# The last third of a GRU gate chain, one unit of the layer further on

### Which function is being tuned?

```python
h = jnp.maximum(_layernorm(x, axis=-1), 0.0)
x = x + L0(h, adj, ...)          # the layer of this change
h = jnp.maximum(_layernorm(x, axis=-1), 0.0)
x = x + L1(h, adj, ...)          # attention over adj.T; then L2 and L3

def L0(states, adj, W_msg, b_msg, W_ih, W_hh, b_ih, b_hh):
    agg = adj @ states
    msg = relu(agg @ W_msg.T + b_msg)
    gi, gh = msg @ W_ih.T + b_ih, states @ W_hh.T + b_hh
    i_r, i_z, i_n = jnp.split(gi, 3, axis=-1)
    h_r, h_z, h_n = jnp.split(gh, 3, axis=-1)
    r, z = sigmoid(i_r + h_r), sigmoid(i_z + h_z)
    n = tanh(i_n + r * h_n)
    return (1.0 - z) * n + z * states
```

### What was edited?

For the tails that run in the loop of the first layer, six steps stand one unit later. Those of the last group stay, and so do `h_t` and `proj`.

```diff
@@ GRU_AT
-            "npre": (12, 13), "n": (14, 14), "mix": (15, 15), "mixed": (16, 16), "to_nodes": (19, 13), "x_new": (20, 19),
-            "keep_x": (21, 20), "stats": (21, 19), "norm": (24, 21), "hT": (27, 18), "h_t": (28, 24), "proj": (30, 21),
+            "npre": (12, 13), "n": (14, 14), "mix": (15, 15), "mixed": (16, 16), "to_nodes": (20, 13), "x_new": (21, 19),
+            "keep_x": (22, 20), "stats": (22, 19), "norm": (25, 21), "hT": (28, 18), "h_t": (28, 24), "proj": (30, 21),
```

### What did one profiled run look like?

The page is one execution under the profiler, slowest core; times in us unless marked ns, Lnnn a source line. Parts: engine busy times, 40 slices in busy tenths (PEclk is TensorE's granted clock), DMA queues, the critical chain, the costliest instruction groups (busy, mean ns, idle before and its releaser), DMA issues.

```text
span 1240.2 us, 19203 instructions
## 1 busy us (share of the span) xinstructions
PE 1179.3 (95%) x5452; PEld 712.7 (57%) x5452; DVE 875.8 (71%) x1686; ACT 774.9 (62%) x1668; POOL 459.9 (37%) x397
## 2 busy tenths in 40 slices
PE   5999999999999899999999999999998899999995
PEld 4777777777777333333333346666665556565653
DVE  5665656656656899888899845667766677777774
ACT  5866676667666655766656344556655667676763
POOL 4644445434445456555656731222222200000000
PEclk9999999999999999999999999999999899999998
DMA  9999999999999667667676658888888577777771
GB/s 323 316 355 340 347 335 351 345 353 347 339 352 339 225 201 241 223 210 237 210 229 216 224 203 305 294 306 304 305 293 290 177 248 261 261 254 265 258 268 51
DMA packets 115557, 341.06 MB, mean 275 GB/s; under 512 B 7728, under 2 KB 17200, under 8 KB 99120
## 3 DMA queue, kind: packets, MB, share of 16 engines
q1 hardware_dynamic: 108672, 337.67, 79.1%
q10 hardware_dynamic: 6832, 2.76, 0.8%
HBM read 271.19 MB, written 69.21 MB: 274 GB/s over the span
## 4 chain that ended last, share of the span: by engine, by line
PE 39%; issue 22%; ACT 1%; POOL 1%; DVE 1%; POOLq 1%; DMA 0%; DVEq 0%; ACTq 0%
PE acc_ps L482 17%; PE t_ps L435 8%; PE t_ps L490 5%; PE t_ps L459 2%; PE t_ps L460 2%; PE t_ps L464 2%; PE e L322 1%; PE t_ps L441 1%; PE e L383 1%; POOLq L1161 0%; ACT split_hi_t L706 0%; PE e L390 0%; DMA ring<-kept 0%; POOL sc L1194 0%; ACT junk L623 0%
## 5 line engine op out<-in xcount | busy, mean ns | idle before, releaser
L1041 DVE TENSOR_TENSOR split_lo_t<-ring,split_hi_t 128x1024 fp32r<-128x1024 f32 (+1 forms) x128 | 229.6, 1796 | 122.5 <-PE t_ps L464 95.0
L1092 DVE TENSOR_TENSOR t_lo<-t_ps,t_hi 128x512 fp32r<-128x512 f32 x256 | 171.9, 687 | 144.3 <-ACT t_hi L778 144.0
L706 ACT ACTIVATE split_hi_t<-ring 128x1024 fp32r<-128x1024 f32 (+1 forms) x128 | 190.1, 1486 | 126.7 <-DMA ring<-kept 126.4
L482 PE MATMUL acc_ps<-att_p,nat_a 128*128 128x512 f32 x512 | 239.2, 605 | 2.7 <-POOL att_p L1250 1.6
L1217 POOL TENSOR_TENSOR t_out<-t_hi,t_lo 128x512 f32<-128x512 f32 x128 | 166.8, 1305 | 198.3 <-DVE t_lo L1092 190.7
L1250 POOL TENSOR_TENSOR att_p<-att_w,ring 128x512 f32<-128x512 f32 x128 | 163.1, 1290 | 120.7 <-PE acc_ps L482 54.5
L482 PEld LDWEIGHTS acc_ps<-att_p,nat_a 128*128 128x128 f32 x512 | 91.2, 189 | 143.4 <-issue 111.1
L778 ACT ACTIVATE t_hi<-t_ps 128x512 fp32r<-128x512 f32 x256 | 149.1, 601 | 36.2 <-PE t_ps L519 33.7
L1083 DVE SCALAR_TENSOR_TENSOR att_w<-t_ps,exp_ms,ring 128x512 f32<-128x512 f32 x252 | 171.7, 739 | 0.0
L519 PE MATMUL t_ps<-ident,ring 128*128 128x128 f32 x1024 | 156.9, 278 | 7.8 <-DMA ring<-in_adj_dram 7.8
L519 PEld LDWEIGHTS t_ps<-ident,ring 128*128 128x128 f32 x1024 | 130.8, 144 | 43.7 <-issue 8.8
(11 more groups left out here) (175 smaller groups left out, 1704.7 us busy)
## 6 DMA issues: line engine op xcount, KB each, us to landing
ring<-in_adj_dram SPq DMA_DIRECT2D x128, 1024.0 KB, 6.2
ring<-kept SPq DMA_DIRECT2D x128, 1024.0 KB, 4.8
kept<-t_out SPq DMA_DIRECT2D x128, 512.0 KB, 8.0
x_all<-in_x_dram SPq DMA_DIRECT2D x8, 256.0 KB, 8.8
out_dram<-x_new ACTq DMA_DIRECT2D x8, 256.0 KB, 5.3
w_nat<-in_L_gnn_W_ih_dram ACTq DMA_DIRECT2D x1, 192.0 KB, 4.5
w_nat<-in_L_gnn_W_hh_dram ACTq DMA_DIRECT2D x1, 192.0 KB, 6.3
w_nat<-in_L_gnn_W_msg_dram ACTq DMA_DIRECT2D x1, 64.0 KB, 2.7
```

Of the source, the lines that this page charges most:

```text
L482: nc.tensor.matmul(acc_ps[:, :], nat_a[:, jb, :], att_p[:, jb % PBUFS, :], start=jb == 0, stop=jb == BLOCKS - 1).then_inc(att_mm, 1)
L706: nc.scalar.activation(split_hi_t[:, k % 4, 0:SPLIT[p], :], ring[:, k % SLOTS, B - SPLIT[p]:B, :], ACT.Copy).then_inc(split_hi, 1)
L1041: nc.vector.tensor_tensor(split_lo_slot(p, k), ring[:, k % SLOTS, B - SPLIT[p]:B, :], split_hi_t[:, k % 4, 0:SPLIT[p], :].bitcast(F32), AL ...
L1092: nc.vector.tensor_tensor(t_lo[:, jb % LAG, :], t_ps[jb % LAG][:, :], t_hi[:, jb % LAG, :].bitcast(F32), ALU.subtract).then_inc(lo_ready, 1)
```

### What were the times without the change?

| what | value |
|---|---|
| time, median of 3 | 1241.67 us (1241.48 to 1242.34) |
| the profiled execution | 1241.97 us, span 1240.2 us |
| granted TensorE clock, mean | 0.992 |
| PE busy | 1179.3 us (95%) |
| DVE busy | 875.8 us (71%) |
| ACT busy | 774.9 us (62%) |
| POOL busy | 459.9 us (37%) |
| DMA queue q1 | 337.67 MB, 79.1% of 16 engines |

### What did the forecast say?

TensorE was taken to set the pace (busy 46.85 of 49.00 us), transfers close behind. Saving 5.5 us at n_t less 2 us at h_new gave 3.5 us gained: 1238.3 us, range 1234.5 to 1242.5.

### Faster or slower?

Run time stayed within half a per cent, up by 0.24%.

| kernel | median us | runs |
|---|---|---|
| before | 1243.45 (1240.59 to 1246.01) | 19 |
| changed | 1246.01 (1242.82 to 1249.52) | 19 |

The ratio is 1.0024, 95% interval 1.0014 to 1.0033: slower, by about 3 us. The profiled execution of the changed kernel took 1249.52 us (span 1247.7 us). It is the slowest of its 19 runs and has the lowest mean granted clock (0.984; the mean of the 19 is 0.988), so its trace shows more of what went wrong than the median does.

A forecast was written before the change was run, and what follows sets the result against it.

The forecast's parts named there:

- The wait for n_t, the result of the gate chain, goes away: First layer's tails: the gate result keeps its place, its transposes come after it; nearly all of 5.5 us goes.
- The saved time comes back at h_new, the normalised values: First layer's tails: TensorE arrives 0.76 us sooner; the wait grows about 0.3 us a group, 2 us over seven.
- The normalisation takes as long at its new unit as at the old one: First layer's tails: normalisation and its transposes stay three units apart; only 1.15 us and one t_lo (0.68 us) were priced.
- first rival: First layer: DMA engines, at share 1.00 and more, take everything back; time stays 1241.5 us (within 0.2%: 0.35).
- opposite case: First layer's tails: both waits shrink, giving about 8.8 us, 1233 us (faster by over 0.2%: 0.55).
- The named way to a slower kernel: Later statistics delay rstd, unit 22's t_out and store; store waits outgrow the gain by 0.5 us a group: 1245 us (0.10).

The follow-up runs named there:

- the first four experiments: Normalisation back at unit 24; GpSimd's t_out behind h_new; only normalisation and h_new transposes moved; only steps up to moments moved: 1241.85, 1241.82, 1245.58, 1247.2 us.

### Why was the prediction wrong?

It forecast 3.5 us gained (1238.3 us); the change cost 3 us (ratio 1.0024).

The main cause is that the normalisation, one unit later, runs beside an instruction of GpSimd and takes 2.11 us in place of 1.11 in every group: with that overlap alone removed the kernel was 0.19% faster than before.

**The wait for n_t, the result of the gate chain, goes away: right.** The transposes of the gate result no longer wait. The 5.5 us over seven groups went from the list of waits.

**The saved time comes back at h_new, the normalised values: right for the part, wrong in the balance.** The forecast held that TensorE comes 0.76 us sooner to a point whose time ScalarE's waits for stores set, and that the extra unit gives back at best 0.47 us of it, so that the wait grows by 0.3 us a group. With only the steps up to the moments moved, the wait for h_new grew by 5.9 us over seven groups, as much as was saved at n_t. With all steps moved it grew by 3.7 us (from 8.1 to 11.8), but with the overlap below taken out it was 0.7 us a group against 1.16 before, shorter and not longer: moving the normalisation and its transposes by a unit took 1.3 us a group off the wait (14.0 against 4.7 us in seven), not 0.47.

**The normalisation takes as long at its new unit as at the old one: this step failed, and it is the main cause.** The forecast priced the move by TensorE's 1.15 us and one more t_lo, and took the normalisation's duration as fixed. It now runs beside GpSimd's t_out (the instruction that puts a transposed strip together), since the t_lo of unit 24 (the low part of that strip) lets both start. One of its four tensor_scalar took 1.35 us in place of 0.34, the four 2.11 in place of 1.11 us, in every group of the loop, and TensorE's wait for h_new was 1.69 us. With all steps in their new places and GpSimd alone held back until h_new was done, the four took 1.11 us, the wait was 0.57 to 0.69 us, and the kernel was 0.19% faster than before (interval 0.08 to 0.29) in place of 0.24% slower: 0.43% of 1244 us, 5.3 us, for 7.1 us less of that wait. With the normalisation alone back at its old unit, which all but ends the same overlap, it was 0.24% faster than before. So the overlap turned a gain of about 2.4 us into a loss of 3.

The sign of it stood in the trace of the kernel before. In the second layer the last group's normalisation starts with another tensor_tensor of GpSimd, and the four tensor_scalar take 2.08 us there (start us, us):

```profile
437.36 2.08 DVE L813 TENSOR_SCALAR h_new<-x_new,mv,rstd 128x128 f32<-128x128 f32 x4
437.58 1.26 POOL L1250 TENSOR_TENSOR att_p<-att_w,ring 128x512 f32<-128x512 f32 x1 [1.12 <-DVE att_p L1114]
```

The Trainium skill, page "SBUF — State Buffer", section "Who interferes with whom", has this: tensor_scalar can run in a mode in which VectorE takes the pair of ports that it shares with GpSimd, and then whichever of the two instructions has the pair keeps it to its end and the other blocks. The trace agrees: in each of the seven groups the long tensor_scalar (1.34 to 1.35 us) starts within 0.02 us of a t_out of 1.27 us and ends about 0.1 us after it. The tensor_scalar that are not beside a t_out last 0.33 to 0.34 us. That it is this pair of ports, and not something else that the two engines share, was not tried by itself.

**The clock was left out, and its share stays open.** The forecast had no term for TensorE's granted clock. Behind three of the seven waits of 1.68 to 1.70 us in the profiled execution it fell, at about 1.7 us each, and over six groups of that trace TensorE was idle no longer than before (12.5 us against 12.7), so two falls are most of the 4.1 us lost there. For the median the record gives no such clear answer. With a matmul of 1.02 us put into that wait no fall was left in the loop of the trace, yet the kernel stayed 0.26% slower than before; since matmul and remaining wait came to 0.15 us a group more than the wait alone, that puts the clock's part at about 1 us of 3, give or take 2 us. By the runs of the changed kernel it may be more: the six with a mean clock of 0.990 or above took 1244.1 us in the mean and the other thirteen 1247.2, against 1243.2 and 1244.5 for such runs of the kernel before (19 and 16 of the 35 taken beside the first four experiments). With only the steps up to the moments moved, where the waits reach 2.47 us, the clock can account for the whole loss: the same matmul took that kernel from 0.47% slower to no difference. The Trainium skill, page "TensorE: Matmul & The Clock Gate", Part 1, says that the clock is passed at half its pulses when TensorE has not been busy enough; the trace agrees in that the falls stand behind waits of 1.68 us and more, and that the transposes of h_new right there took 0.93 to 1.12 us in place of 0.66.

**The transfers: the rival was half right.** The forecast's first rival was that the full DMA engines take the whole gain back. The variants without the overlap wait less: TensorE's waits for VectorE and ScalarE from 60 to 405 us came to 15.2 us before (8.1 for h_new, 5.5 for n_t, 1.6 for h_t, the transposed h_new) and to 8.8 us with the normalisation back at its old unit (3.9 for t_lo, 3.6 for h_t, 1.3 for h_new). That is 6.4 us, but the kernel was only 2.3 to 3 us faster. With GpSimd held back they came to 10.1 us, 5.1 less, and the kernel was 2.4 us faster. There both tail waits had shrunk, by 8.9 us together, as in the forecast's opposite case (8.8 us, 1233 us), but waits for t_lo of 3.8 us had come in, and most of the gain in time was missing. The DMA share from 60 to 412 us is 1.00 before and with the normalisation back, at 346 and 347 GB/s. So the gain does not vanish, but less than half of it reaches the end. The rest shows in the traces as TensorE's own busy time, 283.3 us over six groups in place of 280.1 for as many matmuls, and its weight loads wait 11.3 us for t_lo in place of 2.6 (with the normalisation back). That the full transfers are behind this was not tried by itself.

**The named way to a slower kernel**, a store held up by GpSimd's later rstd, was not the cause: GpSimd does wait for the moments now (9.6 us against 0.7), and ScalarE's waits for stores grew from 37.5 to 47.4 us, but with the moments in their new place and the overlap alone removed the kernel was faster than before, and with the normalisation back at its old unit it was faster with 47.9 us of such waits.

### What carries over to other kernels?

When a step moves by one unit, look at what the unit before it releases on the other engines, and not only at the distance between the step's producer and consumer. A VectorE tensor_scalar put right behind the operation that starts GpSimd took as long here as GpSimd's instruction (1.35 us in place of 0.34); one unit earlier it met only the end of one, in three of seven groups (0.38 us in the mean). Compare the shortest and the longest of one instruction in the trace before: one in four at four times the others was there to be seen. A wait removed ahead of a point whose time other engines set can reappear there, as the 5.5 us did when only the first steps moved, and may there be long enough for TensorE's clock to fall.

### What did the runs show of the hardware that was not expected?

A single idle wait of TensorE of 1.7 to 2.5 us stood ahead of each fall of the granted clock in the loop, though not every such wait had a fall behind it. There were three in seven groups of the changed kernel (waits of 1.7 us) and three in seven with only the steps up to the moments moved (1.4 to 2.5 us). There was none with only the normalisation and its transposes moved, whose waits were 1.3 to 1.7 us, and none behind a wait of 1.88 us in the kernel before. Work without use put into the wait (one matmul of 1.02 us in each of seven groups) made the kernel with only the steps up to the moments moved 0.47% faster.
